# Loads of the next batch in two pairs instead of four, the second pair ahead of the key stacks

**Profiler page.** The page is one execution under the profiler, slowest core; times in us unless marked ns, Lnnn a source line. Parts: engine busy times, 40 slices in busy tenths (PEclk is TensorE's granted clock), DMA queues, the critical chain, the costliest instruction groups (busy, mean ns, idle before and its releaser), DMA issues.

```text
span 1279.2 us, 18294 instructions
## 1 busy us (share of the span) xinstructions
PE 1217.4 (95%) x6052; PEld 828.3 (65%) x6052; DVE 886.4 (69%) x1444; ACT 634.0 (50%) x1104; POOL 887.1 (69%) x565
## 2 busy tenths in 40 slices
PE   8989999999999889999999899999999999999985
PEld 5347777777777666566666576676676676676642
DVE  2444778778878765766876686786786786776755
ACT  1323453555355445555565465465465465465451
POOL 1115477776867754775987788788788788788824
PEclk9979999999999889999999999999999999999997
DMA  9984255446445465424534533533533533534401
GB/s 335 342 290 152 40 214 215 171 149 245 155 166 187 159 188 165 130 65 107 149 84 114 143 85 105 160 85 105 160 83 104 159 84 105 155 85 106 122 29 58
DMA packets 111134, 184.03 MB, mean 144 GB/s; under 512 B 39376, under 2 KB 50960, under 8 KB 105792
## 3 DMA queue, kind: packets, MB, share of 16 engines
q1 hardware_dynamic: 103824, 167.24, 42.8%
q10 hardware_dynamic: 7216, 15.62, 3.9%
HBM read 83.92 MB, written 48.01 MB: 103 GB/s over the span
## 4 chain that ended last, share of the span: by engine, by line
PE 54%; DVE 3%; DMA 3%; SPq 1%; issue 1%; ACT 0%; POOL 0%; ACTq 0%; DVEq 0%; POOLq 0%
PE a_bank L1797 10%; PE a_bank L1846 9%; PE a_bank L107 8%; PE a_bank L108 8%; PE a_bank L1810 8%; PE a_bank L109 8%; DMA hl<-t_rows 3%; PE a_bank L1857 2%; DVE keep L1662 1%; DVE rden L1680 1%; SPq L1312 1%; PE a_bank L1840 1%; PE a_bank L1821 0%; SPq L1325 0%; ACT pt L1559 0%
## 5 line engine op out<-in xcount | busy, mean ns | idle before, releaser
L1559 ACT ACTIVATE pt<-a_bank 128x512 f32<-128x512 f32 x512 | 304.1, 598 | 339.2 <-PE a_bank L1797 331.8
L1662 DVE TENSOR_REDUCE keep<-a_bank 128x1 f32<-128x512 f32 x496 | 333.8, 674 | 194.3 <-PE a_bank L1810 192.8
L1410 POOL TENSOR_TENSOR acc<-acc,pt 128x1024 f32<-128x1024 f32 x120 | 287.3, 2394 | 16.1 <-ACT pt L1559 5.6
L1797 PE MATMUL a_bank<-sq_stack,sk_stack 98*128 98x512 f32 x512 | 217.8, 425 | 2.7 <-POOL keep L1477 1.3
L1810 PE MATMUL a_bank<-sk_stack,sq_stack 96*128 96x512 f32 x496 | 199.1, 401 | 2.3 <-DVE keep L1662 1.6
L1405 POOL TENSOR_TENSOR acc<-pt 128x1024 f32<-128x1024 f32 x60 | 143.6, 2393 | 62.1 <-PE a_bank L1857 44.8
L1797 PEld LDWEIGHTS a_bank<-sq_stack,sk_stack 98*128 98x128 f32 x512 | 96.8, 189 | 90.1 <-issue 56.3
L1088 PE MATMUL g_bank<-m,sf 128*128 128x320 f32 x512 | 140.3, 432 | 1.5 <-ACT g_bank L772 1.5
L1680 DVE RECIPROCAL rden<-a_bank 128x128 f32<-128x128 f32 x128 | 120.4, 944 | 21.0 <-PE a_bank L1840 21.0
L1846 PE MATMUL a_bank<-pt,v 128*32 128x512 f32 x1024 | 125.5, 608 | 0.0
L1088 PEld LDWEIGHTS g_bank<-m,sf 128*128 128x128 f32 x512 | 96.6, 190 | 40.6 <-issue 1.9
(11 more groups left out here) (203 smaller groups left out, 2411.9 us busy)
## 6 DMA issues: line engine op xcount, KB each, us to landing
sq_stack<-qh SPq DMA_DIRECT2D x256, 64.0 KB, 2.0
sk_stack<-kh SPq DMA_DIRECT2D x256, 64.0 KB, 2.0
m<-m_rows SPq DMA_DIRECT2D x8, 1600.0 KB, 6.7
xraw<-in_x_t SPq DMA_DIRECT2D x8, 1024.0 KB, 8.8
xn<-in_x SPq DMA_DIRECT2D x8, 1024.0 KB, 5.3
t_rows<-houth SPq DMA_DIRECT2D x8, 1024.0 KB, 3.9
t_rows<-houtl SPq DMA_DIRECT2D x8, 1024.0 KB, 6.5
hh<-t_rows SPq DMA_DIRECT2D x32, 256.0 KB, 4.0
```

What stands on the lines that cost most here:

```text
L1410: nc.gpsimd.tensor_tensor(acc[:, two, :], acc[:, two, :], pt[:, step + 1, two, :], ALU.add).then_inc(s["sum_done"], 1)
L1559: nc.scalar.activation(pt[:, i, 2 * half + k, :], bank[:, k, :], ACT.Exp).then_inc(s["exp_done"], 1)
L1662: nc.vector.reduce_max(mx[:, half, k, n:n + 1], bank[:, 2 + e % 2, :], AX).then_inc(s["emax_done"], 1)
L1797: nc.tensor.matmul(bank[:, k, :], sk[c % 2][0:3 * DH + 2, j, i * P:(i + 1) * P], sq[c % 2][0:3 * DH + 2, j, :], start=True, stop=True).the ...
```

**Old kernel.**

| | us |
|---|---|
| median of 3 runs | 1280.32 |
| the runs | 1277.44, 1280.32, 1281.08 |
| the profiled execution | 1281.08 |
| its span in the trace | 1279.2 |

**Task.**

```python
def _L1_cond_ref(hidden, w, ln_g, ln_b, Wg, bg, Wb, bb, Wqkv, bqkv, Wp, bp, ...):
    B, N, D = hidden.shape                      # 8, 512, 512
    hd = D // num_heads                         # 16 heads of 32
    h = _sln(hidden, w, ln_g, ln_b, Wg, bg, Wb, bb)
    qkv = (h @ Wqkv.T + bqkv).reshape(B, N, num_heads, hd, 3)
    ...
    energy = jnp.einsum('bhqd,bhkd->bhqk', q, k)
    att = jax.nn.softmax(energy, axis=-1) / D ** 0.5
    out = jnp.einsum('bhqk,bhkd->bhqd', att, v)
    out = jnp.moveaxis(out, 1, 2).reshape(B, N, D)
    out = out @ Wp.T + bp
    h1 = out + hidden
    h2 = _sln(h1, w, ln_g, ln_b, Wg, bg, Wb, bb)
    return h2 + h1
```

**Change tried.** Three things change. The four loads of a chunk each (hh and hl, so eight DMAs of 256 KB) become two loads of two chunks each (four DMAs of 512 KB); two semaphores are waited for instead of four, so chunk 0 now needs chunk 1 as well, and chunk 2 needs chunk 3. The first pair waits for slot 6 of group c = 1 where chunk 0 waited for slot 5. The second pair goes out after the query stacks and the store of y, ahead of the key stacks and the shift row; before, it went out last. In the last batch the load of h_rows moves to the same place and has a semaphore of its own. In the prologue the semaphore of two memsets is split in two, and one wait that already holds is added.

```diff
--- before.py
+++ after.py
@@ -62,7 +62,7 @@
 REGIONS = (("w", 4 * 4 * FC * D), ("rows", 3 * 4 * FC * N + 4 * 2 * P), ("stack0", 4 * (2 * B * HK + 2 * FC * HK + N)),
            ("stack1", 2 * 4 * FC * N), ("out", 2 * 4 * FC * N), ("acc", 4 * NT * D),
            ("end", 0))
-ATTENTION_SEMS = ("w_hi w_lo wv_lo wp_hi wp_lo ld_c t_in0 t_in1 t_in2 t_in3 h_in0 h_in1 rows_in "
+ATTENTION_SEMS = ("w_hi w_lo wv_lo wp_hi wp_lo ld_c t_in0 t_in1 h_in0 h_in1 h4_in rows_in "
                   "stq00 stq01 stq10 stq11 stk00 stk01 stk10 stk11 set_up ones_set q_ready k_ready qh_done ql_done "
                   "kh_done kl_done e_ready emax_done sh_ready sh_hi sh_lo shrow_hi shrow_lo et_ready exp_done "
                   "sum_done pv_done den_ready rden_done o_done oh_done ob_done ol_done v_ready v_done pj_ready h1_done "
@@ -140,7 +140,7 @@
         bank = ctx.enter_context(nc.psum_tensor("p_bank", [P, 8, 512], F32))
 
         s = sems(nc, ctx, "ld_small ld_const ld_wself_q ld_wself_x ld_x20 ld_gb ld_wk0 ld_wk1 ld_wq0 ld_wq1 "
-                          "ld_wout0 ld_wout1 ld_hot ld_bk zeroed cond_in bq_in sq_ready sq_hi sq_split rs_ready z_ready gb_ready "
+                          "ld_wout0 ld_wout1 ld_hot ld_bk zeroed warm_set cond_in bq_in sq_ready sq_hi sq_split rs_ready z_ready gb_ready "
                           "gb_step sf_ready sf_done kh_ready kt_done v_ready v_hi v_done unit_ready unit_dve unit_act "
                           "w1_hi w1_split st_gb st_v st_m0 st_m1 st_m2 st_m3")
         st_m = (s["st_m0"], s["st_m1"], s["st_m2"], s["st_m3"])
@@ -278,7 +278,7 @@
                     dve.wait_ge(s["gb_step"], 4)
                     nc.vector.tensor_tensor(bs8[:, :], gam8[:, :], bt8[:, :], ALU.add).then_inc(s["gb_step"], 2)
 
-            nc.vector.memset(t["spare"][:, 0:N], 0.0).then_inc(s["zeroed"], 1)
+            nc.vector.memset(t["spare"][:, 0:N], 0.0).then_inc(s["warm_set"], 1)
             nc.vector.memset(t["sq"][64:P, :].bitcast(F32), 0.0)
             dve.wait_ge(s["sq_ready"], 1)
             nc.vector.tensor_copy(t["sq"][0:64, :], bank[0:64, 0, :]).then_inc(s["sq_hi"], 1)
@@ -335,7 +335,8 @@
 
         @block.tensor
         def _(pe):
-            pe.wait_ge(s["zeroed"], 2)
+            pe.wait_ge(s["zeroed"], 1)
+            pe.wait_ge(s["warm_set"], 1)
             for n in range(WARM):
                 nc.tensor.matmul(bank[0:64, 7, :], ones64[:, :], t["spare"][:, 0:N], start=True, stop=True)
             pe.wait_ge(s["cond_in"], 16)
@@ -565,9 +567,11 @@
                 sp.wait_ge(s["xl_done"], 4 * B)
                 sp.wait_ge(s["adj_step"], 5 * B)
                 sp.wait_ge(s["t_stored"], 32)
-                for f in range(FC):
+                for part in range(2):
+                    two = slice(2 * part, 2 * part + 2)
                     for k, dst in enumerate((t["hh"], t["hl"])):
-                        sp.dma_start(dst[:, f, :].bitcast(F32), d["t_rows"][0, k, :, f, :]).then_inc(la["t_in%d" % f], 16)
+                        sp.dma_start(dst[:, two, :].bitcast(F32), d["t_rows"][0, k, :, two, :]
+                                     ).then_inc((la["t_in0"], la["t_in1"])[part], 16)
 
             def stacks(c, half):
 
@@ -1161,8 +1165,8 @@
 
                 if c == 0:
                     pe.wait_ge(la["w_lo"], FC * which + f + 1)
-                    if which == 0:
-                        pe.wait_ge(la["t_in%d" % f], 32)
+                    if which == 0 and f % 2 == 0:
+                        pe.wait_ge((la["t_in0"], la["t_in1"])[f // 2], 32)
                 col = slice(which * D + c * P, which * D + (c + 1) * P)
                 last = mm3(nc, bank[:, which, :], t["wqkh"][:, f, col], t["wqkl"][:, f, col],
                            t["hh"][:, f, :], t["hl"][:, f, :], f == 0, f == FC - 1)
@@ -1253,7 +1257,7 @@
         stq = ((s["stq00"], s["stq01"]), (s["stq10"], s["stq11"]))
         stk = ((s["stk00"], s["stk01"]), (s["stk10"], s["stk11"]))
         w_in = t["w_in"]
-        t_in = tuple(s["t_in%d" % f] for f in range(FC))
+        t_in = (s["t_in0"], s["t_in1"])
         h_in, y_out = (s["h_in0"], s["h_in1"]), (s["y_out0"], s["y_out1"])
 
         block = ctx.enter_context(nc.Block())
@@ -1318,17 +1322,19 @@
                 sp.dma_start(sq[c % 2][3 * DH + 1:3 * DH + 2, 2 * half:2 * half + 2, :].bitcast(F32)
                              .rearrange("o k (n c) -> o (k n) c", c=P), sht[:, 1, :].bitcast(F32)).then_inc(s["shrow_lo"], 16)
 
-            def load_t(b, f):
-
-                sp.wait_ge(s["et_ready"], SLOTS * (4 * (b - 1) + 1) + FC + f + 2)
+            def load_t(b, part):
+
+                G = 4 * (b - 1) + 1
+                sp.wait_ge(s["et_ready"], SLOTS * G + 2 * part + 7)
+                two = slice(2 * part, 2 * part + 2)
                 for k, dst in enumerate((hh, hl)):
-                    sp.dma_start(dst[:, f, :].bitcast(F32),
-                                 d["t_rows"][ds(b, 1), k, :, f, :].rearrange("o p n -> (o p) n")).then_inc(t_in[f], 16)
+                    sp.dma_start(dst[:, two, :].bitcast(F32),
+                                 d["t_rows"][ds(b, 1), k, :, two, :].rearrange("o p c n -> (o p) c n")).then_inc(t_in[part], 16)
 
             def load_last(b):
 
                 sp.wait_ge(s["pv_done"], 8 * b)
-                sp.dma_start(v[:, 0], d["h_rows"][b]).then_inc(t_in[0], 16)
+                sp.dma_start(v[:, 0], d["h_rows"][b]).then_inc(s["h4_in"], 16)
 
             def load_rows(b):
                 if not first(b):
@@ -1359,20 +1365,18 @@
                         load_rows(b - 1)
                     if c == 1 and more:
                         load_t(b + 1, 0)
-                        load_t(b + 1, 1)
                     if c < 2 or more:
                         stacks(*ahead(b, c, 2), 0, (0,))
                     if c == 1 and later:
                         store_y(b - 1, 0)
+                    if c == 1 and more:
+                        load_t(b + 1, 1)
+                    elif c == 1:
+                        load_last(b)
                     if c < 2 or more:
                         stacks(*ahead(b, c, 2), 0, (1,))
                     if c < 3 or more:
                         shift_lo(*ahead(b, c, 1), 0)
-                    if c == 1 and more:
-                        load_t(b + 1, 2)
-                        load_t(b + 1, 3)
-                    elif c == 1:
-                        load_last(b)
 
             sp.dma_start(t["wp_raw"][:, :, :], d["wp_t"].rearrange("(c p) o -> p c o", p=P)).then_inc(w_in[3], 16)
             for k, src in enumerate((t["houth"], t["houtl"])):
@@ -1760,7 +1764,7 @@
                     quotient(0)
                 quotient(p)
             hy = last_tiles()
-            dve.wait_ge(t_in[0], 32 * B + 16)
+            dve.wait_ge(s["h4_in"], 16)
             dve.wait_ge(s["rows_in"], 16 * B)
             for i in range(NT + 1):
                 n = 4 * (B - 1) + i
@@ -1860,8 +1864,8 @@
 
             def project(b, c, which, f):
 
-                if c == 0 and which == 0:
-                    pe.wait_ge(t_in[f], 32 * b + 32)
+                if c == 0 and which == 0 and f % 2 == 0:
+                    pe.wait_ge(t_in[f // 2], 32 * b + 32)
                 col = slice(which * D + c * P, which * D + (c + 1) * P)
                 last = mm3(nc, bank[:, (QB, KB)[which], :], t["wqkh"][:, f, col], t["wqkl"][:, f, col],
                            hh[:, f, :], hl[:, f, :], f == 0, f == FC - 1)
```

**Effect.** The edit cost 1.1% of the run time.

| | us |
|---|---|
| median of 4 runs after | 1295.86 (1291.24 to 1297.89) |
| median of 4 runs before, beside them | 1280.05 (1277.44 to 1281.08) |
| ratio after to before | 1.0111, 95% interval 1.0082 to 1.0141 |
| the profiled execution after | 1298.15, span 1296.3 |

What follows compares the result with a forecast made beforehand. TensorE was taken to set the pace in the attention phase. From 1280.3 us, 8 gained and 2 given back made about 1274; the prediction was 1274.5 us, between 1266 and 1284, faster 0.58, same 0.25, slower 0.17.

Steps and rivals of the forecast that it cites:

- the projection's wait for the transfers of t_rows: Attention phase: TensorE's projection waits five times for t_rows, 5.4 us; with chunks 2 and 3 loaded earlier this should go.
- give back the clock as well: Attention phase: without these stalls TensorE also regains clock, scaled from 5.0 us lost on 3.2 us of wait; about 8 us.
- the key stacks and the shift row would be late: Leaving behind 1 MB, they are delayed 0.5 us, with queueing up to 1, in some of seven batches; about 2 us lost.
- the pairing costs nothing but a hidden slot: Row loads: first chunk waits one slot longer, hidden; first pair saves 0.4 us of issue, second adds 0.9.
- The strongest way to the other side: The megabyte delays the key stacks by 2.4 us in all seven batches, 17 us against 8, giving 1289; slower had 0.17.

**Why the prediction was wrong.**

The prediction was 1274.5 us, 1266 to 1284, faster; measured were 1295.9.

The main cause. TensorE works through a batch in four groups of 16 slots, 0 to 3. In every batch but the last, one megabyte of the next batch's rows was put ahead of the 384 KB of key stacks (copies of k by head) and of the 4 KB shift row that TensorE needs at the start of group 2. Both then left later and took longer to land. Counted from slot 6 of group 1, the shift row landed 1.5 to 3.4 us later than before, 2.5 us on average over seven batches, while in the kernel before it had landed only 0.5 to 1.2 us ahead of its use (in six of the seven). TensorE's waits at these scores are 16.1 us in all (12.1 for the shift row and 4.0 for the key stacks), in place of 5.4 us at the projection, and in five of the seven batches they were followed by matmuls at 1.2 GHz. With only half of the megabyte loaded, in the same place, the waits for the shift row fell to 1.2 us and the kernel took 1272.98 us (ratio 0.9958); in the one batch in which the row left at the same time after the first pair (11.45 and 11.46 us), the stall fell from 2.44 to 0.47 us. With the place alone changed, and the loads still one chunk each, the kernel took 1304.99 us (ratio 1.0212).

Point by point:

- That the projection's wait for the transfers of t_rows, 5.4 us, would go: right. It is in no list of the profile after.
- That it would give back the clock as well, 8 us in all: wrong as a sum for the kernel. The 8 us were scaled up from one stretch with two stalls in a row (1.52 and 1.68 us), after which the granted clock was 0.50; the other three waits (0.9, 0.2 and 1.0 us) were followed by the full clock, so less clock was lost before than assumed. And the stall moved from slots 2 and 3 to slot 0 of the same group and cost clock there: over the kernel PE's busy time rose by 5.2 us for the same matmuls.
- That the key stacks and the shift row would be late by 0.5 us of issue and up to 1 us of queueing, "in some of seven batches: about 2 us": this is the term that failed. The waits measured 16.1 us, eight times as much. The issue part held in two batches (0.5 and 0.65 us later) and was 1.0 to 1.6 us in the other five. The queueing was 0.3 to 2.5 us for the shift row, which landed 2.1 to 5.2 us after its issue instead of 1.8 to 3.2, and 1.1 to 3.7 us for the last key stacks. And it came in all seven batches. The prediction saw that there was "hardly more than the 2 us of landing", but did not set the delay against that room: in the batch it looked at, the row landed 2.2 us after its issue and 0.5 us before its use. Delay beyond the room is a stall.
- That the pairing costs nothing but a hidden slot: wrong where the load is late. With the second pair back at the end the projection's wait was 10.8 us, in seven batches, against 5.4 in five, and the kernel took 1284.01 us (ratio 1.0052): slot 2 now waits for chunk 3 too, and the pair landed 5.8 to 7.8 us after its issue where chunk 2 alone had taken 4.6 to 6.7. In the early place the pairing helped, 1295.9 against 1305.0 us, as two issues instead of four left the queue free sooner.
- The strongest way to the other side was this mechanism, 17 us of stalls against 8 gained, 1289 us. The stalls had nearly the size of those measured, 16.1 us; the sum was too mild, as it had the clock only on the side of the gain.

The other parts of the change, the prologue's split semaphore and the earlier load of h_rows in the last batch, stood unchanged in the run with half the bytes, which was faster than the kernel before, so they don't explain the loss.

What the megabyte occupies is the engines, not only the queue it is issued from. Issued by ScalarE's queue 3.5 us after the first pair, it left the kernel at 1275.37 us (ratio 0.9977, interval to 1.0002: a gain is likely, not shown), while the key stacks still took 4.3 us to land. Issued there 7.4 us after it, the kernel took 1289.08 us (ratio 1.0094) with stacks that took 5.5 us. What made the difference between these two was when the megabyte started: in a batch of each in which the shift row left 9.7 us after the first pair, it landed 3.7 us after its issue with the early megabyte and 5.3 us with the late one, and only there did TensorE wait, 1.16 us. The Trainium skill, "DMA: Bandwidth & Descriptors", section "Issuing engines are not separate DMA queues", says that DMAs of the scalar, sync and gpsimd engines run on the same 16 DMA engines and interleave; these two runs agree with it.

One more reading bears on which transfer ends the stall. In the changed kernel the last key stack was issued ahead of the shift row, yet in four batches the scores that need the stack waited on after those that need the row had begun, 1.8 us at most. The Trainium skill, "DMA: Bandwidth & Descriptors", section "Queues, rings and completion order", states that completion is not first in, first out within an issuing engine's queue; the trace agrees. So a small transfer issued last isn't the only one to look at.

Left open: what the other queue would give at exactly the changed kernel's 5.5 us, and why a stall of 2.0 us around 1029 us was followed by the full clock when one of 1.42 and 0.45 us around 727 us was not.

**What to carry to other kernels.**

Before a prefetch is moved ahead in a queue, list what leaves behind it and compare, for each, issue plus landing time in that very stretch with the moment of its use: a transfer that is just in time pays for what is put ahead of it, on whatever queue. Price a new stall with the clock it may cost, as an old one is priced with the clock it would give back, and look at each stall for whether the clock fell. Where bytes can't be made fewer, look for an earlier gap in the engines' traffic: here, from the same queue, a start 3.9 us earlier was worth 14 us (1275.37 against 1289.08).

**What was not expected of the hardware.**

- An issue can block its queue: one 512 KB load took 1.60 us to issue in the changed kernel where its others took 0.3 to 0.6, and with single loads early one of 256 KB took 1.90. An early place therefore costs issue time to all that follows, and it can vary by a microsecond from batch to batch.
- With the second megabyte issued last in both, its last byte landed 5.8 to 7.8 us after the first issue as two 512 KB loads (rows of 4 KB) and 7.1 to 9.7 us as four of 256 KB (rows of 2 KB). The pair was no later in any of the seven batches, and still cost time, as its first half could not be used alone.
- A short stall does not always cost clock: of the seven at the start of group 2, 1.2 to 3.5 us each with the wait for the stacks, five were followed by 1.2 GHz, one of 1.93 us (0.76 and 1.17) among them; those of 1.19 and 2.01 us were not.
